# Routing by a summed slot-to-token table and gathers, in place of scatters

**Profile.** The page is one execution under the profiler, slowest core; times in us unless marked ns, Lnnn a source line. Parts: engine busy times, 40 slices in busy tenths (PEclk is TensorE's granted clock), DMA queues, the critical chain, the costliest instruction groups (busy, mean ns, idle before and its releaser), DMA issues.

```text
span 2662.7 us, 56710 instructions
## 1 busy us (share of the span) xinstructions
PE 2249.4 (84%) x22074; PEld 1749.6 (66%) x22074; DVE 1787.1 (67%) x5382; ACT 1037.6 (39%) x3115; POOL 659.3 (25%) x518
## 2 busy tenths in 40 slices
PE   6888888810699999488579999999998999999997
PEld 5777777710588888355456776666676677666675
DVE  4555555520677775588558787778885877787874
ACT  2333333300233222233335445555443544555542
POOL 0000000035000000577133331223531343223330
PEclk9999999999999999788779999999998999999999
DMA  5000000013523231332100000000001000000000
GB/s 223 3 3 3 3 3 3 3 56 89 136 85 113 78 91 29 114 92 62 64 1 1 1 1 1 1 1 1 24 9 37 13 13 13 13 17 17 13 17 16
DMA packets 62350, 97.33 MB, mean 37 GB/s; under 512 B 13851, under 2 KB 47215, under 8 KB 61023
## 3 DMA queue, kind: packets, MB, share of 16 engines
q1 hardware_dynamic: 48919, 68.24, 8.1%
q0 software_dynamic: 8832, 25.64, 3.1%
q10 hardware_dynamic: 4352, 0.07, 0.1%
HBM read 59.38 MB, written 34.54 MB: 35 GB/s over the span
## 4 chain that ended last, share of the span: by engine, by line
PE 29%; DVE 16%; ACT 4%; issue 2%; POOL 0%; DMA 0%; ACTq 0%; DVEq 0%; POOLq 0%
PE bank L1342 6%; PE bank L1358 5%; PE bank L1416 4%; PE bank L1315 3%; PE bank L1392 2%; DVE qk_rows L1604 2%; PE bank L1405 2%; DVE ss L1609 2%; PE bank L1385 2%; PE bank L1383 2%; PE bank L1371 1%; DVE pr L1649 1%; DVE xn_raw L1676 1%; DVE pr L1637 1%; DVE rs L1608 1%
## 5 line engine op out<-in xcount | busy, mean ns | idle before, releaser
L1260 POOL TENSOR_TENSOR qk_rows<-qk_rows,rs 128x512 f32<-128x512 f32 x128 | 165.3, 1291 | 810.5 <-DVE rs L1608 810.5
L603 ACT ACTIVATE gelu<-p_h,b 128x360 f32<-128x360 f32 x192 | 107.8, 562 | 262.6 <-PE p_h L551 262.6
L446 POOL DMA_INDIRECT slots<-rows,put x64 | 62.6, 978 | 584.4 <-DVEq L1783 565.2
L1637 DVE CUSTOM_DVE_ANT_0 pr<-bank,mask 128x128 f32<-128x128 f32 (+1 forms) x512 | 158.2, 348 | 64.5 <-PE bank L1385 62.2
L1315 PE MATMUL bank<-wqkv_hi,hs_hi 128*128 128x512 f32 x384 | 165.7, 432 | 12.9 <-DVE wqkv_lo L1181 12.9
L1342 PE MATMUL bank<-xn_hi,w1f_hi 128*128 128x512 f32 (+1 forms) x352 | 147.4, 419 | 27.2 <-ACT on L1510 21.7
L1533 ACT ACTIVATE sq<-bank 128x512 f32<-128x512 f32 x128 | 76.5, 597 | 223.2 <-PE bank L1315 180.2
L565 PE MATMUL p_y<-w_hi,hid_hi 128*120 128x256 f16 x576 | 157.0, 273 | 0.0
L565 PE MATMUL p_y<-w_hi,hid_lo 128*120 128x256 f16 x576 | 157.0, 273 | 0.0
L565 PE MATMUL p_y<-w_lo,hid_hi 128*120 128x256 f16 x576 | 156.9, 272 | 0.0
L271 DVE SCALAR_TENSOR_TENSOR keep<-t_f,cell 128x32 f32<-128x32 f32 x256 | 49.0, 192 | 159.0 <-ACT t_f L208 159.0
(11 more groups left out here) (281 smaller groups left out, 7186.9 us busy)
## 6 DMA issues: line engine op xcount, KB each, us to landing
w_raw<-in_L_ffn_W SPq DMA_DIRECT2D x16, 1024.0 KB, 7.4
slots<-zero SPq DMA_DIRECT2D x9, 960.0 KB, 21.4
rin<-slots SPq DMA_DIRECT2D x24, 360.0 KB, 3.9
expert_rows<-yout POOLq DMA_DIRECT2D x24, 360.0 KB, 4.2
xt<-in_xT_tb SPq DMA_DIRECT2D x4, 1024.0 KB, 10.1
xr<-in_x_rows SPq DMA_DIRECT2D x8, 512.0 KB, 4.2
x_kept<-x SPq DMA_DIRECT2D x16, 256.0 KB, 2.4
x_chunk<-x_kept SPq DMA_DIRECT2D x16, 256.0 KB, 2.7
```

Of the source, the lines that this page charges most:

```text
L603: nc.scalar.activation(gelu[u % 3][:, :], p_h[u % 3][:, :], ACT.Gelu, bias=b1[c // CPE][:, j:j + 1], scale=1.0 / W_SCALE).then_inc(gelu_re ...
L1260: nc.gpsimd.tensor_tensor(t, t, rs[m % 2][:, :], ALU.add).then_inc(added, 1)
L1637: last = V.tensor_tensor_reduce(out=pr[g][b % 3][:, i:j], in0=bank[S_BANKS[g]][:, i:j], in1=mask[:, i:j], scale=-1.0, scalar=3e38, op0=ALU ...
```

**Starting point.**

| what | value |
|---|---|
| time, median of 3 | 2667.91 us (2664.66 to 2668.66) |
| profiled execution: time, span | 2664.42 us, 2662.7 us |
| busy: PE, DVE, ACT, POOL | 84%, 67%, 39%, 25% |
| landing of a load of 360 slot rows, median | 3.9 us |
| first rows turned on PE at | 677.51 us (1.46 us for 6) |
| first rows' two halves on DVE at | 679.01 and 679.95 us (0.91 us each) |
| one recurrence step, near its end | 2.0 us (f gate's tanh at 533.36 and 535.39 us) |
| DVE idle ahead of keep in the recurrence | 159.0 us over 256 steps |
| mean granted clock of TensorE | 0.964 |

**Reference program.**

```python
gates = softmax(xf @ Wg.T); topw, topi = top_k(gates, 2)
C = int(round(2 * T * 1.05 / 8))                  # capacity 1075
e_ord = topi.T.reshape(-1)                        # all first choices, then all second ones
cnt = place of each choice among those of its expert
within = cnt < C; pos = where(within, cnt, C)
buf = zeros((E, C + 1, D)).at[e_ord, pos].add(xf[tok_ord])[:, :C]
h = gelu(buf @ W1 + b1); y = h @ W2 + b2          # for each expert
out = sum over k of topw[k] * within[k] * y[e, min(pos, C - 1)]
x = x + out                                       # then convolution, scan, transformer
```

**Patch.** The recurrence loads the routing masks and the first expert's weights, splits these weights in 64 parts between its steps, and stores each finished tile of 128 rows to DRAM in token order. Nothing is zeroed. Routing takes each slot number apart into a group of 120 (sub) and a row in it; it builds zero/one matrices of both, multiplies one by the token number, and sums their product over tokens on TensorE into a table slot to token (empty slots give a fixed token). The table of the first two experts (18 columns) is made in routing, that of the others (54 columns) in the first expert's chunks. GpSimd gathers the experts' rows by that table, and SyncE stores the results. In the combine stage the convolution's accumulators move from SBUF to PSUM, the turned rows have one PSUM buffer in place of two, and the loops of that stage are unrolled.

```diff
-        sp.wait_ge(zero_ready, 1)
-        rows = 8
-        sv = slots.rearrange("(a p r) d -> a p (r d)", p=120, r=rows)
-        for a in range(NSLOT // (120 * rows)):
-            sp.dma_start(sv[a], zero[0:120, :]).then_inc(zeroed, 16)
-        sp.wait_ge(zeroed, 16 * (NSLOT // (120 * rows)))
+        sp.wait_ge(loaded, 32)
+        sp.dma_start(mem["route_masks"][:, :, :], A["route_masks"]).then_inc(loaded, 16)
+        sp.dma_start(mem["iota"][:, :, :], A["iota"].rearrange("p (n e) -> p n e", e=E)).then_inc(loaded, 16)
+        sp.dma_start(mem["keepcol"][:, :, :], A["keepcol"].rearrange("p (a n) -> p a n", n=NT)).then_inc(loaded, 16)
+        sp.wait_ge(w_loaded, 32)
+        for m, name in enumerate(("L0_ffn_W1", "L0_ffn_W2")):
+            sp.dma_start(e_raw[m][:, :, :], A[name][0].rearrange("(k p) n -> p k n", p=P)).then_inc(w_loaded, 16)
+        for n in range(T // P):
+            sp.wait_ge(rows_ready, n + 2)
+            sp.dma_start(h_rows[n * P:(n + 1) * P, :], rows[:, n, :]).then_inc(h_stored, 16)
...
+        def expert_part(n):
+            m, o = divmod(n // 2 * E_PART, KD * HID)
+            raw, hi, lo = (a[:, :, :].rearrange("p k n -> p (k n)")[:, o:o + E_PART] for a in (e_raw[m], *e_half[m]))
+            if n == 0:
+                dve.wait_ge(w_loaded, 64)
+            if n % 2 == 0:
+                nc.vector.tensor_scalar(hi, raw, E_SCALE, None, ALU.mult).then_inc(w_hi, 1)
+            else:
+                dve.wait_ge(w_hi, 2 + n // 2 + 1)
+                nc.vector.scalar_tensor_tensor(lo, raw, E_SCALE, hi, ALU.mult, ALU.subtract)
+
+        E_PARTS = 2 * (2 * KD * HID // E_PART)
+        E_FIRST = 4
...
+                if i >= E_FIRST and t % XB in (0, 3) and part < E_PARTS:
+                    expert_part(part)
+                    part += 1
...
+        pe.wait_ge(in_sub_ready, 1)
+        for j in range(JS):
+            if j % JG == 0:
+                pe.wait_ge(one_hot, j // JG + 2)
+            last = nc.tensor.matmul(p_tab[:, :], in_row[:, j, :], in_sub[:, j, 0:EARLY], start=(j == 0), stop=(j == JS - 1))
+        last.then_inc(tab_sum, 1)
...
+        then(V.tensor_scalar(off[:, :, :], pos[:, :, :], float(CAP - 1), None, ALU.min))
+        then(V.scalar_tensor_tensor(sl[:, :, :], idx[:, :, :], float(STRIDE), off[:, :, :], ALU.mult, ALU.add))
+
+        then(V.tensor_scalar(part[:, :, :], sl[:, :, :], 1.0 / SUB, 1.0 / (2 * SUB) - 0.5, ALU.mult, ALU.add))
+        then(V.tensor_scalar(up[:, :, :], part[:, :, :], 1.5 * 2.0 ** 23, None, ALU.add))
+        then(V.tensor_scalar(sub_f[:, :, :], up[:, :, :], -1.5 * 2.0 ** 23, None, ALU.add))
+        then(V.tensor_scalar(miss[:, :, :], fits[:, :, :], -NOWHERE, NOWHERE, ALU.mult, ALU.add))
+        then(V.tensor_tensor(key[:, :], sub_f[:, :, :].rearrange("p k n -> p (k n)"), miss[:, :, :].rearrange("p k n -> p (k n)"), ALU.add))
+        then(V.scalar_tensor_tensor(p_row[:, :, :], sub_f[:, :, :], -float(SUB), sl[:, :, :], ALU.mult, ALU.add))
+        find_subs(V, mem, 0, EARLY)
+        flat_row = p_row[:, :, :].rearrange("p k n -> p (k n)")
+        for c in range(GROUPS):
+            js = slice(c * JG, (c + 1) * JG)
+            V.tensor_tensor(in_row[:, js, :], flat_row[:, js].unsqueeze(2).broadcast_to([P, JG, SUB]),
+                            row_no.unsqueeze(1).broadcast_to([P, JG, SUB]), ALU.is_equal).then_inc(one_hot, 1)
+
         by_half = lambda a, k: a[:, k, :].rearrange("p (h m) -> p m h", h=L // P)
         for k in range(TOP):
-            then(V.tensor_tensor(cw[:, :, k, :], by_half(gk, k), by_half(fits, k), ALU.mult))
-        then(V.tensor_scalar(off[:, :, :], pos[:, :, :], float(CAP - 1), None, ALU.min))
-        then(V.scalar_tensor_tensor(sl[:, :, :], idx[:, :, :], float(STRIDE), off[:, :, :], ALU.mult, ALU.add))
-        then(V.tensor_scalar(miss[:, :, :], fits[:, :, :], -DROPPED, DROPPED, ALU.mult, ALU.add))
-        then(V.tensor_tensor(miss[:, :, :], miss[:, :, :], sl[:, :, :], ALU.add))
-        V.tensor_copy(put[:, :, :], miss[:, :, :]).then_inc(put_ready, 1)
-        for k in range(TOP):
+            V.tensor_tensor(cw[:, :, k, :], by_half(gk, k), by_half(fits, k), ALU.mult)
             V.tensor_copy(get[:, :, k, :], by_half(sl, k))
+        dve.wait_ge(tab_sum, 1)
+        V.tensor_scalar(tok[:, 0:EARLY], p_tab[:, :], float(ID0), None, ALU.add).then_inc(tok_ready, 1)
...
-        pool.wait_ge(put_ready, 1)
-        for n in range(NT):
-            for k in range(TOP):
-                nc.gpsimd.indirect_dma_start(slots, bass.IndirectOffsetOnAxis(put[:, k, n:n + 1], 0), rows[:, n, :], None,
-                                             bounds_check=NSLOTS - 1, oob_is_err=False).then_inc(scattered, 16)
-        pool.wait_ge(scattered, 16 * NT * TOP)
+        pool.wait_ge(loaded, 80)
+        number_subs(pool, mem, 0, EARLY, 1)
+
+
+def find_subs(dve, mem, a, b):
+
+    wide = [P, TOP * NT, b - a]
+    dve.tensor_tensor(mem["in_sub"][:, :, a:b], mem["key"][:, :].unsqueeze(2).broadcast_to(wide),
+                      mem["slot_consts"][:, a:b].unsqueeze(1).broadcast_to(wide), ALU.is_equal).then_inc(mem["one_hot"], 1)
+
+
+def number_subs(pool, mem, a, b, n_ready):
+
+    wide = [P, TOP * NT, b - a]
+    pool.wait_ge(mem["one_hot"], n_ready)
+    pool.tensor_tensor(mem["in_sub"][:, :, a:b], mem["in_sub"][:, :, a:b],
+                       mem["slot_consts"][:, NSUB + SUB:].unsqueeze(2).broadcast_to(wide), ALU.mult).then_inc(mem["in_sub_ready"], 1)
...
+        def biases(e):
+
+            if e >= 2:
+                sp.wait_ge(y_ready, 3 * CPE * (e - 1) + 3 * CB)
+            sp.dma_start(b1[e % 2][:, :], A["b1T"][:, e * KH:(e + 1) * KH]).then_inc(b_in[e % 2], 16)
+            sp.dma_start(b2[e % 2][:, :], A["L0_ffn_b2"][e:e + 1, :].broadcast_to([P, D])).then_inc(b_in[e % 2], 16)
+
+        def store(u):
+            sp.wait_ge(y_ready, 3 * (u + 1) + 3 * CB)
+            sp.dma_start(yv[u], yout[u % 2][:, :, :]).then_inc(y_stored[u % 2], 16)
+
+        biases(0)
+        biases(1)
+        weights(1)
+        for timed, dram, _ in orders:
+            for tt in range(TT):
+                sp.dma_start(dram.rearrange("(m t) b k h -> t b m (k h)", t=TT)[tt],
+                             timed[tt * B:(tt + 1) * B, :, :, :].rearrange("b m k h -> b m (k h)")).then_inc(order_written, 16)
+        for u in range(CPE * E):
+            store(u)
+            e = u // CPE
+            if u % CPE == 0 and e + 2 < E:
+                weights(e + 2)
+            if u % CPE == CPE - 1 and e + 2 < E:
+                biases(e + 2)
         for d, src in mem["scan_loads"]:
             sp.dma_start(d, src).then_inc(mem["scan_loaded"], 16)
...
+            sp.wait_ge(y_stored[q], 16 * (CB // 2) * NI)
...
+        def rest_of_table():
+
+            pe.wait_ge(in_sub_ready, 2)
+            pe.wait_ge(y_ready, 3 * 2 + 3 * CB)
+            for j in range(TOP * NT):
+                last = nc.tensor.matmul(p_y[2][:, 0:NSUB - EARLY], in_row[:, j, :], in_sub[:, j, EARLY:NSUB], start=(j == 0), stop=(j == TOP * NT - 1))
+            last.then_inc(tab_sum, 1)
...
+                    dve.wait_ge(tab_sum, 2)
+                    nc.vector.tensor_scalar(tok[:, EARLY:NSUB], p_y[2][:, 0:NSUB - EARLY], float(ID0), None, ALU.add).then_inc(tok_ready, 1)
+
+        find_subs(nc.vector, mem, EARLY, NSUB)
         take(0, 0)
...
-        def store(i, q):
-            for c in range(q * CPE, (q + 1) * CPE):
-                pool.wait_ge(y_ready, 3 * (CB * i + c + 1) + 3 * CB)
-                pool.dma_start(yv[bass.ds(i * CB + c, 1)].rearrange("o p s d -> (o p) s d"), yout[c % 2][:, :, :]).then_inc(y_stored[c % 2], 16)
-
-        with pool.Fori(0, NI - 1) as i:
-            store(i, 0)
-            store(i, 1)
-        store(NI - 1, 0)
-        store(NI - 1, 1)
-        for q in range(2):
-            pool.wait_ge(y_stored[q], 16 * (CB // 2) * NI)
+        def fetch(u):
+            if u >= 3:
+                pool.wait_ge(turned, CB + u - 2)
+            for n in range(3):
+                col = 3 * u + n
+                nc.gpsimd.indirect_dma_start(rin[u % 3][:, n, :], None, h_rows, bass.IndirectOffsetOnAxis(tok[:, col:col + 1], 0),
+                                             bounds_check=T - 1, oob_is_err=False).then_inc(r_in[u % 3], 16)
+
+        pool.wait_ge(mem["h_stored"], 16 * NT)
+        pool.wait_ge(tok_ready, 1)
+        for u in range(3):
+            fetch(u)
+        number_subs(pool, mem, EARLY, NSUB, 1 + 4 + 1)
+        for u in range(3, CPE * E):
+            if 3 * u == EARLY:
+                pool.wait_ge(tok_ready, 2)
...
-    acc = [[sb(f"acc{q}_{r}", [P, PAIR, L]) for r in range(2)] for q in range(2)]
...
-    p_u = [pb(f"p_u{q}", [NS, C2]) for q in range(2)]
+    p_uu = pb("p_uu", [P, C2])
+    p_u = [p_uu[q * NS:(q + 1) * NS, :] for q in range(2)]
+    acc = [pb(f"p_acc{q}", [P, PAIR, L]) for q in range(2)]
     p_2 = [pb(f"p_2{q}", [P, PAIR, L]) for q in range(2)]
```

(138 more changed lines are left out.)

81 lines of the change are left out of this document (25 added, 56 removed).

**Predicted.** The prediction took the scatters to bound the experts' start, with TensorE idle for 117 us on the path. Terms: 90 + 2 + 21 - 5 - 5 - 5 = 98 us, from 2667.9 to 2570 us; range 2545 to 2592.

**After the run.** Run time went down by 4.3%.

The kernel after takes 2552.06 us (median of 4 runs, 2549.51 to 2556.77) where the kernel before takes 2667.75 us beside it (4 runs, 2664.66 to 2668.66). The ratio is 0.957, with a 95% interval of 0.9554 to 0.9587. The forecast was 2570 us with a range of 2545 to 2592.

The account below looks back on a forecast made before the run.

Parts of the forecast that it names:

- From the start of routing to the first product: Routing to first expert product: without zeroing and scatters the product comes near 594 us instead of 684.4, 90 us gained.
- The small operations and the zero/one matrices: Routing on VectorE: nine small operations, one of 1,152 and four of 1,920 elements take about 2, 1.5 and 10 us.
- The 14 us for the last table products: End of routing: last table products, stage boundary, three gathers at 1.28 us, landing, turning and row split, about 14 us.
- The masks: Before routing: loading the masks earlier gives about 2 us.
- The parts split in the recurrence: Recurrence: the parts of the first expert's weights split there fit VectorE's idle time, at no cost.
- The combine stage: Combine stage: PSUM accumulators let gathers run beside the convolution; pair 23.65 to about 20 us, six pairs, about 21 gained.
- The experts losing 5 us to the gathers: Expert stage: 72 gathers now compete with VectorE, which may lose some 5 us.
- The rest of the table: First expert: making the rest of the table costs 5 us of TensorE.
- The stage boundary: Experts to combine stage: small loads that SyncE issues only behind the last store cost 5 us.
- The way to a slower time, gathers held in each of the experts' chunks: Experts: VectorE holds gathers, 24 chunks each 5 us more, recurrence 10 us slower; about 2700 us; chance of slower 0.02.

**Why the prediction was nearly right, and short by 18 us.**

The change made the kernel faster by 115.7 us (2667.75 to 2552.06 us) where 98 us were forecast. **The main cause is that the 64 scatters are gone from the way to the first expert product.** With 62 of the 64 left out and nothing else changed (most of the experts' rows then stay zero), the first expert product came 81.0 us earlier (603.4 instead of 684.4 us) and the kernel took 2584.7 us (one run) instead of 2669.2 us. **The second cause is the convolution's accumulators in PSUM**: with them alone put back into SBUF the kernel took 2581.67 us (2580.74 to 2583.56) instead of 2552.06 us, or 0.967 of the kernel before instead of 0.957.

- **From the start of routing to the first product: forecast 90 us gained, measured 87.1 us.** Two errors partly covered each other, which is luck. The small operations and the zero/one matrices, sized by number of elements from a row of the kernel before, ended 3.6 us sooner than forecast (8.34 us measured where 10 us were forecast for the four large ones). The 14 us for the last table products, the stage boundary, three gathers, their landing, and the turning and halves of the first rows were really 20.4 us: the forecast took 1.28 us for each gather and had neither a first gather of 4.05 us, taken while VectorE compares 3,456 elements for 3.76 us, nor 7.95 us from the third gather's issue to the turned rows. The product itself was forecast near 594 us, without the masks' gain, and came at 591.55 us; routing had started 5.7 us earlier.
- **The masks: forecast 2 us, measured 4.1 us.** VectorE waited 5.87 us for the load of the masks ahead of the first operation of routing, and waits 1.73 us for TensorE now. The term was mis-sized; the difference of these two waits is the gain.
- **The parts split in the recurrence: forecast to fit VectorE's idle time, and they do.** The recurrence ends at 539.23 us instead of 540.84 us. VectorE was idle 159.0 us ahead of one of its operations there. With the split taken out of the recurrence and put at the head of the expert stage, the recurrence ended at 539.83 us, so the 64 parts cost it nothing that these traces show. The kernel took 2558.05 us in that one run, 6.0 us more, and its expert stage 396.0 us instead of 388.2 us.
- **The combine stage: forecast 21 us, measured 29.8 us; this is the step that failed, in its size.** The mechanism was right: a gather of 9.73 us beside the convolution became one of 1.0 us, and from 1040 us on VectorE waits for no rows. The forecast was 3.5 us for each of six pairs of batches. Measured, the long gather stood in five pairs only (9.07 us once, 9.73 or 9.74 us four times), but each of them became 5.4 us shorter (the five took 118.8 us and take 91.6 us), which is 27.2 us. The last pair and the end of the stage give about 3.0 us more; an operation of GpSimd (the subtraction that makes x_lo) that took 5.70 us beside VectorE's convolution there takes 1.30 us now, but what that alone is worth was not isolated. The first pair takes 0.4 us back. A pair was forecast at 20 us and takes 18.3 us, because the forecast counted only VectorE's idle time ahead of the gathered rows, 11.8 us in three pairs. The same row of the kernel before said that the operation behind these waits took 922 ns in the mean, and it takes 469 ns now: twelve of them in three pairs are another 5.4 us, 1.8 us a pair. 23.65 - 3.9 - 1.8 is 17.9 us, and the first two operations of a convolution cost 0.5 us more since they write PSUM (0.80 and 0.73 us instead of 0.54 and 0.48 us), which gives 18.4 us. VectorE is busy in nearly all of it (91.1 of 92 us), so a pair can't be shorter without less work on VectorE.
- **What holds the gather is a second input from SBUF.** With the accumulators in SBUF and the loops unrolled, a pair took 23.45 us and one gather 9.73 us again. With the loops put back and the accumulators in PSUM, the kernel took 2555.1 us (2552.81 to 2556.07) and a pair 18.6 us, so unrolling VectorE's and ScalarE's loops plays no part (TensorE's stayed unrolled). With the fourteen accumulating operations reading PSUM but writing SBUF, a pair took 18.9 us and the gathers 1.0 us: an output in SBUF is not enough for the hold. An accumulator read from SBUF and written to PSUM was not run. The Trainium skill, page "SBUF — State Buffer", section "🔬 SBUF: two separate sides", says that VectorE and GpSimd share one pair of SBUF ports under an exclusive lock for a whole instruction, which a VectorE operation with two SBUF inputs takes against a GpSimd operation that reads SBUF. The traces agree on the two inputs in these five pairs and differ in the stage's first convolution, where the same operations with two SBUF inputs let a gather through in 1.01 us. That the hold went on over fourteen separate operations of about 0.67 us each is what the measurement adds.
- **The experts losing 5 us to the gathers: they lose nothing.** That step failed too. The expert stage is 4.3 us longer, and the 54-column table products take 3.67 us with a wait of 0.61 us in front: that is all of it. The 63 gathers and the multiply in it took 104 us of GpSimd, where its stores took 18 us before, while TensorE stayed 99% busy at a granted clock of 1.00. TensorE sets the pace there, so what VectorE and GpSimd may take from each other is not seen in the end.
- **The rest of the table: forecast 5 us, measured 4.3 us. The stage boundary: forecast 5 us, measured 3.1 us.** VectorE was idle 6.35 us ahead of the first operation of the combine stage and is idle 9.43 us now, since the ten small loads are issued only behind the last store (between 980.6 and 986.7 us).
- **The way to a slower time, gathers held in each of the experts' chunks, did not come.** Some gathers were longer there (1.71 and 2.86 us against 1.09 us for an undisturbed one, and 4.05 us for the very first), but they were issued ahead of need, and TensorE stayed 99% busy.

By the two profiled executions the gain is 115.3 us, 17.3 us over the forecast sum of 98. Of these 8.8 us are the combine stage, 5 the experts' contention that did not come, 2.1 the masks, 1.9 the boundary, 1.6 the recurrence and 0.7 the rest of the table; the way to the first product takes 2.9 us back, and 0.1 us is left over small stretches.

**What to carry to other kernels.**

A series of indirect DMAs on the critical path is priced by its interval times its count (64 at 1.28 us were 82 us here); where the list of places is made of small numbers, turning "scatter to the slot" into "compute which row each slot wants, then gather as the rows are needed" moves all but the first gathers under the compute. When a GpSimd operation is far longer than its like, see what VectorE does at that time: one SBUF input replaced by PSUM freed it here at a price of 0.5 us in 23.65 us. And when costing such a wait, count what the operations behind it are stretched by as well as the idle time in front: both come from the same group of rows.

**What the runs showed of the hardware.**

- **The first convolution of the stage does not hold the gathers, and why is open.** In the run with the accumulators back in SBUF, the same twelve operations with two SBUF inputs ran at 1013.11 us, and a gather beside them took 1.01 us (the first line is VectorE's, the second GpSimd's, from the timeline of that run):

```profile
1013.11 8.03 DVE L1000 SCALAR_TENSOR_TENSOR s_acc<-x,cnd,s_acc 128x512 f32<-128x512 f32 x12
...
1017.01 1.01 POOL L869 DMA_INDIRECT yk<-expert_rows,get_seq  x1 [0.30 <-issue]
```

  Thirty microseconds later a gather beside them took 9.73 us. So the accumulator's input from SBUF was needed for the hold in these runs, but is not enough for it. No run here was made to tell what else is.
- **It goes the other way too.** A VectorE operation of 2,048 columns with two SBUF inputs took 8.27 us instead of 2.29 us when it started 0.12 us ahead of a GpSimd multiply of 5.99 us with two SBUF inputs. The two durations add up: 2.29 + 5.99 = 8.28 us.
- **Rows gathered beside a large load come late.** From the third gather's issue to the first rows turned it is 7.95 us while SyncE's next weights (2 MB) and 16 small writes move (the DMA engines 86% busy), and 2.94 us where these are issued later. The Trainium skill, page "DMA: Bandwidth & Descriptors", section "🔬 Anatomy of one DMA — SWDGE (gpsimd) path", puts a single DMA of GpSimd at about 2.0 us plus its bytes over 436 GB/s; an estimate by it is 2.3 us for the 120 KB of one gather. The undisturbed 2.94 us is near it, the 7.95 us is not.
- **The recurrence became 1.6 us shorter for a reason that was not isolated.** TensorE pauses once for about 1.8 us near 38 us in the kernel before, behind nine stores of 960 KB of zeros (issued between 6 and 19 us, with a median of 21.4 us from issue to landing). The two kernels that zero ended the recurrence at 540.8 and 541.1 us, those that don't at 539.2 to 539.8 us; that the stores cause it is argued from this alone.
